# Two of the eight closing blocks of an adaLN transformer layer with a routed FFN go from VectorE to GpSimd

## What was changed

GpSimd does all three operations of blocks 3 and 6, each after the load of that block has landed; VectorE does them for blocks 0, 1, 2, 4, 5 and 7. GpSimd counts its steps in a new semaphore `fp_out`, and a store waits on that one or on `f_out`, by its block. To make room for the new semaphore, `const_set` is dropped and its one use, behind a memset at the start, goes to `pool_set`. The loads, the stores and their order in each queue stay.

```diff
+        POOL_BLOCKS = (3, 6)
+
         def store_rows(eng, g):
-            eng.wait_ge(s["f_out"], g + 1)
+            if g in POOL_BLOCKS:
+                eng.wait_ge(s["fp_out"], 3 * POOL_BLOCKS.index(g) + 3)
+            else:
+                eng.wait_ge(s["f_out"], g + 1 - len([b for b in POOL_BLOCKS if b < g]))
             eng.dma_start(out_v[:, 2 * g:2 * g + 2, :], x2[:, 2 * g:2 * g + 2, :]).then_inc(s["out_done"], DMA)
...
-            pool.memset(threes[:, :], 1.5).then_inc(s["const_set"], 1)
-            pool.wait_ge(s["const_set"], 1)
+            pool.memset(threes[:, :], 1.5).then_inc(s["pool_set"], 1)
+            pool.wait_ge(s["pool_set"], 5)
...
+            for n, g in enumerate(POOL_BLOCKS):
+                sums = y_in[:, g, :, 0:D]
+                pool.wait_ge(y_loaded[g], DMA)
+                pool.tensor_tensor(sums, sums, y_in[:, g, :, D:2 * D], ALU.add).then_inc(s["fp_out"], 1)
+                pool.wait_ge(s["fp_out"], 3 * n + 1)
+                pool.tensor_tensor(sums.rearrange("p (q r) d -> p q r d", q=2), sums.rearrange("p (q r) d -> p q r d", q=2),
+                                   gb_bc[:, 2 * g:2 * g + 2, :].rearrange("p q (u d) -> p q u d", u=1).broadcast_to([P, 2, 2, D]),
+                                   ALU.mult).then_inc(s["fp_out"], 1)
+                pool.wait_ge(s["fp_out"], 3 * n + 2)
+                rows = x2[:, 2 * g:2 * g + 2, :].rearrange("p q (r d) -> p (q r) d", r=2)
+                pool.tensor_tensor(rows, rows, sums, ALU.add).then_inc(s["fp_out"], 1)
...
-            def add_rows(g):
-                dve.wait_ge(s["f_gated"], g + 1)
+            def add_rows(g, n):
+                dve.wait_ge(s["f_gated"], n + 1)
...
-            for g in range(PAIRS):
+            for n, g in enumerate(g for g in range(PAIRS) if g not in POOL_BLOCKS):
                 sums = y_in[:, g, :, 0:D]
                 dve.wait_ge(y_loaded[g], DMA)
                 dve.tensor_tensor(sums, sums, y_in[:, g, :, D:2 * D], ALU.add).then_inc(s["f_sum"], 1)
-                dve.wait_ge(s["f_sum"], g + 1)
+                dve.wait_ge(s["f_sum"], n + 1)
                 sums4 = sums.rearrange("p (q r) d -> p q r d", q=2)
                 dve.tensor_tensor(sums4, sums4, gb_of(g), ALU.mult).then_inc(s["f_gated"], 1)
-                add_rows(g)
+                add_rows(g, n)
```

More of the change, by code:

```diff
@@ L240, in program @@
         ps_b = psum("ps_b", [P, 512])
-        names = """ident_set const_set dve_set pool_set w_loaded c_loaded x_first x_loaded x2_loaded b_loaded filled act_set
+        names = """ident_set dve_set pool_set w_loaded c_loaded x_first x_loaded x2_loaded b_loaded filled act_set
             c_exped c_chain ct_done ct_copied mod_done mod_chain mods_ready tr_done tr_copied fold_done fold_copied bfold_done bfold_copied
@@ L256, in program @@
             y_stored0 y_stored1 y_stored2 y_stored3 y_stored4 y_stored5 y_loaded0 y_loaded1 y_loaded2 y_loaded3
-            y_loaded4 y_loaded5 y_loaded6 y_loaded7 f_sum f_gated f_out
+            y_loaded4 y_loaded5 y_loaded6 y_loaded7 f_sum f_gated f_out fp_out
             out_done""".split()
```

## What the kernel has to compute

```python
x = x + ga * attention(layernorm(x) * (1 + ca) + sa)      # x: [16, 256, 128] fp32
h = layernorm(x) * (1 + cb) + sb
# 7 routed experts, top 2 for each token, and one shared expert
logits = h @ router_w.T
top_vals, top_idx = jax.lax.top_k(logits, 2)
top_w = softmax(top_vals)
mixed = sum over the two chosen experts of top_w * swiglu_e(h)  +  swiglu_shared(h)
x = x + gb * mixed                                         # gb: one row for each of the 16 batches
```

## Where the time went without the edit

| what | us |
|---|---|
| median of 3 runs | 553.11 (551.6 to 553.14) |
| profiled execution, its own time | 551.15 |
| its span | 549.4 |
| TensorE busy in the span | 478.6 (87%) |
| VectorE busy | 331.7 (60%) |
| ScalarE busy | 221.7 (40%) |
| GpSimd busy | 230.5 (42%) |

### One profiled run, no edit

One profiled execution on the slowest core, in us unless ns is written; L12 is line 12 of the kernel. 1 busy time (PEld: TensorE's weight loads), 2 busy tenths in 40 slices (PEclk: granted clock), 3 DMA queues, 4 the chain that ended last, 5 costly groups with the idle time before them and its releaser, 6 DMA issues.

```text
span 549.4 us, 11136 instructions
## 1 busy us (share of the span) xinstructions
PE 478.6 (87%) x3494; PEld 361.5 (66%) x3495; DVE 331.7 (60%) x842; ACT 221.7 (40%) x376; POOL 230.5 (42%) x420
## 2 busy tenths in 40 slices
PE   3747999999999999986899968999999999999800
PEld 3434555556565565564556748999999999999800
DVE  5487877778888883664454453444445454444337
ACT  3214666575756677540443322333333333333200
POOL 8604315443776567845650000444334443334410
PEclk9977999999999999999799998999999999999955
DMA  3844330342314112169410027667777777777177
GB/s 101 254 166 163 117 121 6 116 139 80 118 66 142 36 60 99 49 221 312 82 39 0 0 97 268 241 249 281 266 269 268 268 268 272 281 267 262 70 229 241
DMA packets 55544, 90.45 MB, mean 165 GB/s; under 512 B 6795, under 2 KB 32962, under 8 KB 55362
## 3 DMA queue, kind: packets, MB, share of 16 engines
q1 hardware_dynamic: 44662, 70.28, 36.4%
q0 software_dynamic: 4736, 10.05, 6.1%
q10 hardware_dynamic: 6112, 9.71, 5.3%
HBM read 21.98 MB, written 13.08 MB: 64 GB/s over the span
## 4 chain that ended last, share of the span: by engine, by line
PE 73%; DVE 11%; DMA 6%; issue 3%; ACT 2%; POOL 1%; SPq 1%; ACTq 0%; POOLq 0%; DVEq 0%
PE ps_b L1864 12%; PE ps_mx L1836 10%; PE ps_s L1836 10%; PE ps_o L1609 9%; DVE mx L770 4%; DMA w_down<-in_L_ffn_w_down_dram 4%; PE ps_mx L1559 4%; PE ps_s L1774 3%; PE ps_mx L1762 2%; PE ps_mx L1765 2%; PE ps_s L1590 2%; PE ps_o L1762 2%; PE ps_o L1765 2%; PE ps_o L1828 2%; PE ps_a L1534 2%
## 5 line engine op out<-in xcount | busy, mean ns | idle before, releaser
L701 POOL DMA_INDIRECT results<-x_all x76 | 73.4, 966 | 166.1 <-DVE x_all L1226 154.0
L1467 ACT ACTIVATE act_g<-ps_mx 128x512 f32<-128x512 f32 x76 | 45.5, 598 | 113.5 <-PE ps_mx L1836 112.6
L1220 DVE TENSOR_TENSOR hid<-act_g,ps_s 128x512 f32<-128x512 f32 x76 | 52.2, 687 | 64.3 <-PE ps_s L1836 64.3
L770 DVE TENSOR_REDUCE mx<-ps_mx 128x4 f32<-128x1024 f32 x60 | 73.1, 1218 | 15.7 <-PE ps_mx L1559 15.7
L1311 ACT ACTIVATE probs<-ps_s 128x1024 f32<-128x1024 f32 x64 | 65.4, 1022 | 39.5 <-PE ps_s L1590 39.0
L1864 PE MATMUL ps_b<-w_down,hid 128*128 x608 | 74.2, 275 | 0.9 <-DVE x_all L1226 0.9
L647 POOL DMA_INDIRECT rows_sorted<-x_all,pos x64 | 63.4, 991 | 23.9 <-issue 16.6
L1836 PE MATMUL ps_mx<-rowsT,h2T 128*128 128x256 f32 x456 | 71.4, 293 | 2.1 <-DVE rowsT L1213 2.1
L1864 PEld LDWEIGHTS ps_b<-w_down,hid 128*128 128x128 f32 x608 | 70.9, 192 | 1.1 <-issue 1.1
L1609 PE MATMUL ps_o<-probs,V 128*32 128x256 f32 x512 | 68.8, 388 | 0.0
L1836 PE MATMUL ps_s<-rowsT,h2T 128*128 128x256 f32 x456 | 68.0, 285 | 0.0
(11 more groups left out here) (267 smaller groups left out, 708.5 us busy)
## 6 DMA issues: line engine op xcount, KB each, us to landing
h2T<-w_gate SPq DMA_DIRECT2D x38, 512.0 KB
h2T<-w_up SPq DMA_DIRECT2D x38, 512.0 KB
x_all<-rows_sorted SPq DMA_DIRECT2D x38, 130.0 KB, 2.2
QS<-split_q_hi SPq DMA_DIRECT2D x14, 256.0 KB
KS<-split_k_hi SPq DMA_DIRECT2D x14, 256.0 KB
x<-in_L_attn_x_dram SPq DMA_DIRECT2D x1, 2048.0 KB, 8.2
h2T<-h2c SPq DMA_DIRECT2D x8, 256.0 KB, 2.3
y_in<-results SPq DMA_DIRECT2D x4, 512.0 KB, 8.8
```

The lines of the kernel that those rows point to most:

```text
L701: pool.indirect_dma_start(results, bass.IndirectOffsetOnAxis(ap=rows_in[k][:, m, ID_COL:ID_COL + 1].bitcast(U32), axis=0), y_rows[k][:, m, ...
L770: dve.tensor_reduce(mx[h][:, c // 2, :].rearrange("p (e g) -> p e g", e=2)[:, :, 2 * (c % 2):2 * (c % 2) + 2], bank, AX.X, ALU.max)\
L1220: dve.tensor_tensor(hid[par][:, 2 * h:2 * h + 2, :].rearrange("p c t -> p (c t)"), act_g[h][:, :], up_ps[h], ALU.mult)\
L1467: act.activation(act_g[h][:, :], gate_ps[h], ACT.Silu).then_inc(s["silu_done"], 1)
```

## Measured

Slower: a run takes 0.54% more time than it did.

The changed kernel takes 556.0 us (median of 22 runs, 554.04 to 558.8) against 553.0 us for the kernel before (22 runs): ratio 1.0054, 95% interval 1.0038 to 1.0071, some 3.0 us slower.

A forecast was written before the change was run, and what follows sets the result against it. The prediction took VectorE to bound the kernel's end: six instructions fewer save 4.1 us, turns with GpSimd give back 4.1 to 6.2, the middle being net +1.0 us: 554.1 us, range 550.0 to 556.0.

The forecast's parts named there:

- What bounds the stage: Kernel's end: VectorE bounds it, 24 closing instructions of 0.69 us without a wait after the first; loads hardly limit.
- Taking six away: Closing stage: blocks 3 and 6 leaving VectorE saves six instructions, 4.1 us, all of it on the path.
- Whether the two engines run beside each other: Closing stage: whether GpSimd's six added instructions of 1.04 us run beside VectorE's; taking turns was held likeliest.
- The price of a turn: Closing stage, one instruction of each engine: 1.38 us if only moving data excludes the other, 1.73 if whole instructions do.
- the middle: Closing stage: between net nothing and net +2.1 us for six turns, taken as +1.0 us, 554.1 us.
- the first case: Closing stage: only moving data excludes the other engine; a turn is 1.38 us, six give back 4.1: net nothing.
- the span's end: Program's end: the span ends when the last store is in, 2.6 us behind VectorE's last instruction.
- The fast rival: Closing stage: engines run side by side, span ends at 546.2, gain 3.2 us, 549.9 us; chance about one in five.
- its highest case: Closing stage: each GpSimd instruction holds VectorE up its full 1.04 us, six times, against 4.1 saved: 555.2 us.

## Afterwards

### Why it came out 3 us slower, and where the prediction was off

**The cause.** The kernel became 3.0 us slower (553.0 to 556.0) because the work moved to GpSimd stayed on VectorE's path, and because it kept GpSimd busy too close to the end. The closing stage, counted from the issue of its first load, grew from 23.9 to 26.8 us. VectorE and GpSimd took turns at reading SBUF, so that VectorE's 18 instructions ran for 18.3 us where 24 had run for 16.5: 1.8 us more. GpSimd's closing DRAIN, which the end of the program waits for, made another 0.9: the span ended 3.5 us behind VectorE's last instruction, before it was 2.6. The 0.2 us left are the first block, which landed 5.0 us after its load's issue and not 4.8; two kernels in which VectorE did all eight blocks differed by 0.3 there. With GpSimd on the early blocks 1 and 3, which takes the DRAIN off the end and keeps the turns, the stage took 25.9 us.

**What bounds the stage** was read rightly: VectorE's 24 instructions of 0.69 us ran without a wait after the first. Taking six away was forecast to give VectorE 4.1 us; with no arithmetic on GpSimd it ended 17.4 us after the first load's issue, against 21.3, 3.9 earlier. That all of this lies on the program's path did not hold: the stage became only 2.1 us shorter, as GpSimd's DRAIN, behind one memset of one column, ended last even there.

**Whether the two engines run beside each other** was the open question, and taking turns was taken as likeliest. It is so, and the two runs that changed one side each tell what it needs. With VectorE's second input moved to PSUM its instructions took 0.69 us beside GpSimd's; with GpSimd's replaced by memsets of 0.99 us, which only write, they took 0.69 too. Only where VectorE reads two inputs from SBUF and GpSimd reads SBUF did they take 1.63 to 1.75. The Trainium skill, "SBUF — State Buffer", section "Who interferes with whom", states the same condition: the second input comes through a read interface that GpSimd shares, and an instruction of GpSimd that only writes does not contend. The traces agree on who holds up whom, by these numbers; the interface itself no run shows.

The prediction said that no row of the kernel before shows GpSimd arithmetic beside a VectorE instruction with both inputs in SBUF. There are such rows, with small instructions:

```profile
138.09 0.60 POOL L635 TENSOR_TENSOR beats<-beats,ties 128x196 f32<-128x196 f32 x1
...
138.42 0.34 DVE L926 TENSOR_TENSOR prod<-picked,place 128x56 f32<-128x56 f32 x1
...
204.52 0.21 DVE L926 TENSOR_TENSOR prod<-picked,place 128x56 f32<-128x56 f32 x1
```

The VectorE instruction takes 0.34 us in the three of its five rows of this size where it starts beside that one of GpSimd, and ends 0.07 us behind it; it takes 0.21 in the other two. The waiting could have been read from them.

**The price of a turn was mis-sized.** The prediction had two cases: if only the moving of data excludes the other engine, a turn of both is 0.54 us for VectorE and 0.84 for GpSimd, 1.38; if whole instructions do, it is 1.73. It took the middle, +1.0 us for VectorE over the kernel before. Measured is 1.67. After GpSimd's end VectorE needs 0.55 us, 0.14 less than its 0.69; after VectorE's end GpSimd needs 1.11, 0.15 less than the 1.26 that its instruction took where VectorE did not hold it up. So the first case is what happened, the start of each instruction passing while the other engine works, and the term that was wrong is GpSimd's: 1.11 and not 0.84. It came from rows of 1.04 us whose second input is one number for each 128 elements, where the closing instructions have two full inputs. Six instructions of VectorE took 10.0 us in place of 4.1, 5.9 given back against 4.1 saved: +1.8 for VectorE and not +1.0.

**The step that was missing is GpSimd's DRAIN.** The prediction took the span's end as the last store's, 2.6 us behind VectorE, and never asked when GpSimd's own queue would be finished. GpSimd ends with a DRAIN that is over 7.3 to 7.5 us behind its last instruction, whatever that was: a scatter (before), a TENSOR_TENSOR (the changed kernel), a memset of one column. Before the change it was over 18 us ahead of the end. After it, GpSimd's last instruction ended at 547.5 and its DRAIN at 554.8, and SyncE, done at 553.9, had to wait; the span ended at 555.0. By itself, as one memset of 0.10 us behind VectorE's last instruction, this cost 0.81%, 4.5 us.

**The fast rival** was 549.9 us, one chance in five, if the engines worked side by side. They do not with these inputs, and side by side would not have been enough. They were made to, with VectorE reading from PSUM: VectorE ended 3.9 us earlier than before, and the time was the same as before (ratio 1.0000, 0.9973 to 1.0027), since the program waited 5.0 us for GpSimd's DRAIN after the last store was in. With blocks 3 and 6 on GpSimd there was no gain to be had even without any contention.

The forecast 554.1 us meant a change of 0.2%; measured is 0.54%. The 556.0 us lie just at the upper end of the range given, and nothing in the sum led there: its highest case was 555.2. That the range held it is in part luck, as the DRAIN was no term of it.

### What to carry to other kernels

Before arithmetic with two SBUF inputs is split between VectorE and GpSimd, count the two as one engine: an instruction of each, 128x512 fp32, took 1.67 us together, against 0.69 for VectorE's alone. A block moved, three instructions, costs VectorE 2.9 us and frees 2.1. In these runs it was otherwise only where VectorE read one input from PSUM or GpSimd only wrote.

Take the price of an instruction from a row with the same inputs: with one small input read over and over GpSimd took 1.04 us, with two full ones 1.26.

Count GpSimd's last instruction plus some 7.5 us as a path of its own to the end of the program. If GpSimd is given work at all, give it the early blocks: blocks 1 and 3 made the stage 0.9 us shorter than blocks 3 and 6, though still 2.0 longer than with all eight on VectorE.

When an engine is relieved, look at when its inputs land: with both costs taken away (GpSimd on blocks 1 and 3, VectorE's second input from PSUM), 2.0 us of what VectorE had been spared came back as waits for loads.

### What was not expected of the hardware

The closing DRAIN of GpSimd ends 7.3 to 7.5 us behind its last instruction in every trace here, where that of VectorE, begun with its last instruction, took 0.72 to 0.73 us and SyncE's 13 ns. What it waits for is not shown.

GpSimd's instructions took 1.26 us, not 1.04, in the closing stage, beside a VectorE that read one input from PSUM and also where one ran ahead of a waiting VectorE instruction with both inputs in SBUF. The second input is the likely reason: from 0.20 us for 128x4 and 0.60 for 128x196 with two full inputs, the estimate for 128x512 is 1.25. No run took away the loads and stores that ran beside it, so a share of theirs is not ruled out.
